# A spectral solve on one Trainium2 core: table products moved into the forward transform, deeper store and load buffers, a later wait

**Profiler page.** How to read it: one execution, slowest core, us unless ns; L and a number is a source line. 1 busy time by engine, 2 the same in 40 slices (tenths; PEclk the granted TensorE clock), 3 DMA queues, 4 the chain that set the end, 5 groups by cost and what they waited for, 6 DMA issues and landing times. The chain is left out here.

```text
span 3246.0 us, 89212 instructions
## 1 busy us (share of the span) xinstructions
PE 2670.2 (82%) x38313; PEld 2156.6 (66%) x38313; DVE 2019.4 (62%) x3842; ACT 1280.1 (39%) x2979; POOL 733.6 (23%) x1307
## 2 busy tenths in 40 slices
PE   5985655899889989989876869677888888859999
PEld 3375653555646577877865757466677677759999
DVE  5056440478797877967959888797887781002333
ACT  1331321434424345555543535343455544532222
POOL 0600000212121022422422313041343233420000
PEclk7587787989899999999988989797998899976787
DMA  4525245223131135745625335160231133455673
GB/s 177 103 67 113 57 57 106 79 96 110 48 133 51 51 63 114 139 85 113 138 51 106 63 70 112 21 131 10 92 102 50 54 104 97 130 134 138 169 185 99
DMA packets 562600, 310.02 MB, mean 96 GB/s; under 512 B 484616, under 2 KB 495496, under 8 KB 561368
## 3 DMA queue, kind: packets, MB, share of 16 engines
q1 hardware_dynamic: 520896, 183.58, 27.6%
q0 software_dynamic: 41312, 120.73, 11.2%
HBM read 162.85 MB, written 141.30 MB: 94 GB/s over the span
## 5 line engine op out<-in xcount | busy, mean ns | idle before, releaser
L1350 DVE SCALAR_TENSOR_TENSOR arena<-arena,psum 128x512 f32<-128x512 f32 (+2 forms) x608 | 399.0, 719 | 292.6 <-PE psum L981 292.2
L1313 DVE TENSOR_TENSOR arena<-arena 128x960 f32<-128x960 f32 (+24 forms) x480 | 419.0, 873 | 16.6
L1308 DVE TENSOR_TENSOR arena<-arena 128x960 f32<-128x960 f32 (+8 forms) x600 | 406.4, 727 | 8.2
L918 PE MATMUL psum<-arena 128*32 128x256 f32 (+1 forms) x2904 | 267.9, 433 | 115.7 <-DMA arena<-plain 74.5
L835 POOL COPY arena<-arena 128x512 f32<-128x512 f32 (+2 forms) x160 | 86.8, 588 | 1149.3 <-ACT arena L1123 1149.3
L960 PEld LDWEIGHTS psum<-arena 32*32 32x32 f32 x9280 | 156.8, 116 | 246.0 <-issue 231.7
L981 PE MATMUL psum<-arena 32*128 32x64 f32 x9280 | 311.4, 282 | 9.8 <-ACT arena L1144 9.8
L981 PEld LDWEIGHTS psum<-arena 32*128 32x128 f32 x9280 | 290.2, 196 | 34.0 <-ACT arena L1144 20.4
L960 PE MATMUL psum<-arena 32*32 32x64 f32 x9280 | 182.7, 232 | 126.3 <-DVEq L1342 114.7
L922 PE MATMUL psum<-arena 128*32 128x256 f32 (+1 forms) x3696 | 267.8, 374 | 0.0
L1123 ACT COPY arena<-arena 32x128 f32<-32x128 f32 (+3 forms) x496 | 222.0, 448 | 31.3 <-DVE arena L1350 12.5
(11 more groups left out here) (121 smaller groups left out, 4867.5 us busy)
## 6 DMA issues: line engine op xcount, KB each, us to landing
blocks<-arena POOLq DMA_DIRECT2D x145, 256.0 KB, 2.5
arena<-blocks SPq DMA_DIRECT2D x290, 128.0 KB, 2.8
kept<-arena POOLq DMA_DIRECT2D x145, 256.0 KB, 3.1
arena<-kept SPq DMA_DIRECT2D x145, 256.0 KB, 2.9
xhat<-arena SPq DMA_DIRECT2D x32, 580.0 KB, 13.0
arena<-xhat SPq DMA_DIRECT2D x580, 32.0 KB, 2.6
yhat<-arena POOLq DMA_DIRECT2D x290, 64.0 KB, 2.5
arena<-x SPq DMA_DIRECT2D x8, 2048.0 KB, 10.3
```

The source lines that it names most:

```text
L918: pe.matmul(columns[quadrant(p)].rearrange("p (a k) n -> p a k n", k=m), K["ident"][:, quadrant(p)], spread(base[:, 0:m, :], 1, n), start= ...
L1308: ins = dve.tensor_tensor(pr, spread(R[:, t, :, :, j], 3, 2 * w_), both, ALU.mult)
L1313: link(dve.tensor_tensor(rest, rest, pr[:, :, h], op))
L1350: ins = dve.scalar_tensor_tensor(old, old, K["mask"][:, piv:piv + 1], upd_bank(u, c)[:, 0:L * n].rearrange("p (t n) -> p t n", n=L), ALU.m ...
```

**Starting point.**

| | before |
|---|---|
| median of 3 runs | 3236.74 us (3235.59 to 3256.79) |
| profiled execution | 3247.75 us, its span 3246.0 us |
| TensorE matmul busy | 2670.2 us (82%) |
| VectorE busy | 2019.4 us (62%) |
| ScalarE busy | 1280.1 us (39%) |
| GpSimd busy | 733.6 us (23%) |
| DMA, moved in all | 310.02 MB, mean 96 GB/s |
| mean granted TensorE clock | 0.857 of full speed |

**Computes.**

```python
xp = jnp.pad(x, ((0, 0), (0, 0), (PAD, PAD), (PAD, PAD)))
n = h + 2 * PAD                      # 34
xfft = jnp.fft.rfft2(xp, norm='ortho')
...
vfft = jnp.fft.rfft2(weight, s=(n, n), norm='ortho')
wfft = vH @ vfft
eps = jnp.mean(jnp.diagonal(wfft, axis1=-2, axis2=-1), axis=-1) * perturb_ratio
wfft = wfft + eps[..., None, None] * jnp.eye(m, dtype=wfft.dtype)
ortho = I - 2.0 * (vfft @ jnp.linalg.solve(wfft, vH))
zfft = W @ xfft
z = jnp.fft.irfft2(zfft, norm='ortho')[:, :, PAD:-PAD, PAD:-PAD] + bias[:, None, None]
...
x = x + conv(_gn(x), weight, bias)
```

**Patch.** The 64 table units become 48 (for the last four slabs only the 64 columns per row that are stored are computed, in two units instead of four). They leave the first block, and the second block runs one of them after each third of a sample in the first half, from the second sample on. They use one PSUM bank, which the first transpose gives up (two banks become one); their rows in SBUF go from two slabs of two parts to one slab of two parts. VectorE's wait for the first half's 16 stores to `xhat` moves from ahead of the second half's first normalisation to ahead of its first write to `xs`. In the solver `staged` goes from 2 to 8 slots; the "pre" quads per job go from 42, 42, 42, 19 to 45, 45, 45, 10; the loads of `kept` for the last 63 final quads use 8 buffers of their own, where the first group's matrices were, instead of the 4 of `part_in`.

```diff
-PRE = [0, 42, 84, 126, NQ]
+PRE = [0, 45, 90, 135, NQ]
+NST, NTAIL = 8, 8
...
-                    for p in range(NP):
-                        if p >= 2:
-                            sp.wait_ge(s_term, 8 * (p - 1))
-                        sp.dma_start(rows_in[0:ND, p % 2, :], shift_mats[:, B * p:B * p + B, :].rearrange(
-                            "d i m -> d (i m)")).then_inc(s_rows[p % 2], 16)
...
-                    for u in range(NP * 8):
-                        p, r, n = u // 8, u // 4 % 2, u % 4
...
-                        pe.matmul(psum[(0, 1, 2, 6)[u % 4]][0:TN, :], K["tcoef"][0:ND, r * TN:(r + 1) * TN],
-                                  rows_in[0:ND, p % 2, 512 * n:512 * n + 512], start=True, stop=True).then_inc(s_term, 1)
...
+        rows_in = a(2, B * C)
+        term_rows = a(2, B * C)
+        T_UNITS = [(p, r, n) for p in range(NP) for r in range(2) for n in range(4 if p < LB else 2)]
+        t_end = lambda p, r: 1 + max(u for u, t in enumerate(T_UNITS) if t[0:2] == (p, r))
+        T_STORES = lambda p: len(BLOCKS[p]) * 2 * 2
+        def t_cols(rows, u):
+            p, r, n = T_UNITS[u]
+            rows = rows.rearrange("d (i m) -> d i m", m=C)
+            return rows[:, 4 * n:4 * n + 4, :] if p < LB else rows[:, 8 * n:8 * n + 8, L:]
+        def t_bank(u):
+            return psum[1][0:TN, :].rearrange("d (i m) -> d i m", m=C if T_UNITS[u][0] < LB else L)
...
-        TA, S1, TB, S2 = [psum[0:2], psum[2:4], psum[4:6], psum[6:8]]
+        TA, S1, TB, S2 = psum[0], psum[2:4], psum[4:6], psum[6:8]
...
+                @block.gpsimd
+                def _(pool):
+                    for p in range(NP):
+                        for r in range(2):
+                            pool.wait_ge(s_term_cp, t_end(p, r))
...
+                                    pool.dma_start(plain[k0:k1, blk, lo:lo + B, :], src[at:at + n]).then_inc(s_term_out[r], 16)
...
+                                    pool.dma_start(to, src[at + n:at + NTERM * n]).then_inc(s_term_out[r], 16)
...
+                    def copy_term(u):
+                        p, r, n = T_UNITS[u]
+                        if p and n == 0:
+                            act.wait_ge(s_term_out[r], 16 * sum(map(T_STORES, range(p))))
+                        act.wait_ge(s_term, u + 1)
+                        act.copy(t_cols(term_rows[0:TN, r, :], u), t_bank(u)).then_inc(s_term_cp, 1)
...
+                                u = 3 * (b - 1) + j
+                                if h == 0 and 0 <= u < len(T_UNITS):
+                                    copy_term(u)
...
-                        if c:
-                            pe.wait_ge(s_ta_cp, 2 * (c - 1) + j + 1)
+                        if c or j:
+                            pe.wait_ge(s_ta_cp, 2 * c + j)
...
+                    def term(u):
+                        p, r, n = T_UNITS[u]
+                        if r == 0 and n == 0:
+                            pe.wait_ge(s_rows[p % 2], 16 * (p // 2 + 1))
+                        if u:
+                            pe.wait_ge(s_term_cp, u)
+                        pe.matmul(t_bank(u), K["tcoef"][0:ND, r * TN:(r + 1) * TN], t_cols(rows_in[0:ND, p % 2, :], u),
+                                  start=True, stop=True).then_inc(s_term, 1)
...
+                                u = 3 * (b - 1) + j
+                                if h == 0 and 0 <= u < len(T_UNITS):
+                                    term(u)
...
                     def copy_2(c, j):
+                        if c == HALF and j == 0:
+                            dve.wait_ge(s_stored, 16 * NP * 2)
...
-                        if h:
-                            dve.wait_ge(s_stored, 16 * NP * 2)
                         norm(h * HALF)
...
-        staged = early(2, QUAD, 2 * L)
+        staged = early(NST, QUAD, 2 * L)
...
+        tail_in = Carve(BASE_SOLVE)(NTAIL, QUAD, 2 * L)
...
+        TAIL = before("final", len(jobs) - 1)
+        def part_of(m):
+            n, buf = (m, part_in) if m < TAIL else (m - TAIL, tail_in)
+            slots = 4 if m < TAIL else NTAIL
+            return buf[:, n % slots], S[f"{'part' if m < TAIL else 'tail'}_in{n % slots}"], 16 * (n // slots + 1)
...
-                        if m >= 4:
+                        if m >= TAIL:
+                            sp.wait_ge(S["y_done"], max(TAIL, m + 1 - NTAIL))
+                        elif m >= 4:
                             sp.wait_ge(S["y_done"], m - 3)
...
                         act.wait_ge(S["pre_done"], m + 1)
-                        if m >= 2:
-                            act.wait_ge(S[f"pre_stored{m % 2}"], 16 * (m // 2))
+                        if m >= NST:
+                            act.wait_ge(S[f"pre_stored{m % NST}"], 16 * (m // NST))
```

More of the change, by code:

```diff
@@ L300, in build @@
             s_chain, s_diag, s_trace, s_shift, s_ad_out = map(sem, ["s_chain", "s_diag", "s_trace", "s_shift", "s_ad_out"])
[L301 to L304, removed]
             per = 4
@@ L388, in _ @@
                                  psum[4 + g % 2][:, 0:n * C].rearrange("p (t c) -> p t c", c=C)).then_inc(s_a_copied, 1)
[L389 to L395, removed]
                 @block.vector
@@ L434, in build @@
                 sem, ["s_ta", "s_ta_cp", "s_s1", "s_s1_cp", "s_tb", "s_tb_cp", "s_s2", "s_s2_cp"])
+            s_rows = [sem("s_rows0"), sem("s_rows1")]
+            s_term, s_term_cp = sem("s_term"), sem("s_term_cp")
+            s_term_out = [sem("s_term_out0"), sem("s_term_out1")]
             with nc.Block() as block:
@@ L437, in _, with load_rows @@
                 def _(sp):
+                    def load_rows(p):
+                        if p >= 2:
+                            sp.wait_ge(s_term, t_end(p - 2, 1))
+                        sp.dma_start(rows_in[0:ND, p % 2, :], shift_mats[:, B * p:B * p + B, :].rearrange(
+                            "d i m -> d (i m)")).then_inc(s_rows[p % 2], 16)
                     sp.dma_start(tab, fourier).then_inc(s_tab, 16)
+                    load_rows(0)
+                    load_rows(1)
                     for q in range(4):
+                        for p in ((2,), (3,), (4, 5), (6, 7))[q]:
+                            load_rows(p)
                         sp.wait_ge(s_ta, 2 * (4 * q + 4))
@@ L450, in _ @@
                     sp.wait_ge(s_stored, 16 * NP * 2 * 2)
+                @block.gpsimd
[3 more added lines that the diff above has]
+                            pool.wait_ge(s_term_cp, t_end(p, r))
+                            for blk, h in BLOCKS[p]:
+                                cols = slice(L * (p % LB), L * (p % LB) + L)
+                                src = term_rows[:, r, :].rearrange("a (i m) -> a i m", m=C)[:, :, L * h:L * h + L]
+                                lo = 2 * B * (p % LB) + B * r
+                                at = 0
+                                for k0, k1 in ((0, KM), (KM, NK2)):
+                                    n = k1 - k0
+                                    pool.dma_start(plain[k0:k1, blk, lo:lo + B, :], src[at:at + n]).then_inc(s_term_out[r], 16)
+                                    to = terms[blk, r, k0:k1, :, cols].rearrange("k (m i) c -> (k m) i c", i=B)
+                                    pool.dma_start(to, src[at + n:at + NTERM * n]).then_inc(s_term_out[r], 16)
+                                    at += NTERM * n
+                    for r in range(2):
+                        pool.wait_ge(s_term_out[r], 16 * sum(map(T_STORES, range(NP))))
                 @block.scalar
@@ L458, in copy_a @@
                         act.copy(x_t[:, c % 2, 4 * j:4 * j + 4, :],
-                                 TA[j][:, :].rearrange("p (k c) -> p k c", c=C)).then_inc(s_ta_cp, 1)
+                                 TA.rearrange("p (k c) -> p k c", c=C)).then_inc(s_ta_cp, 1)
                     def copy_1(c, j):
@@ L471, in _ @@
                         act.activation(y0, r0, ACT.Sqrt).then_inc(s_y0, 1)
-                        for b in range(HALF + 1):
+                        for b in range(HALF + 3):
                             for j in range(3):
@@ L475, in _ @@
                                     copy_a(h * HALF + b, j)
-                                if b:
+                                if 0 <= b - 1 < HALF:
                                     copy_1(h * HALF + b - 1, j)
+                                u = 3 * (b - 1) + j
+                                if h == 0 and 0 <= u < len(T_UNITS):
+                                    copy_term(u)
                 @block.tensor
@@ L483, in tr_a @@
                             pe.wait_ge(s_norm, c + 1)
-                        if c:
-                            pe.wait_ge(s_ta_cp, 2 * (c - 1) + j + 1)
+                        if c or j:
+                            pe.wait_ge(s_ta_cp, 2 * c + j)
                         for k in range(4 * j, 4 * j + 4):
-                            ins = pe.transpose(TA[j][:, (k % 4) * C:(k % 4) * C + C],
+                            ins = pe.transpose(TA[:, (k % 4) * C:(k % 4) * C + C],
```

(40 more changed lines are left out.)

8 lines of the change are left out of this document (removed).

**Forecast.** It took TensorE as the limit in the transform's first half, where the units return, leaving 55 of 103 us. The gains 55 + 18 + 20 + 15 = 108 us off 3236.7 gave 3129 us, range 3095 to 3170.

**Effect.** Run time went down by 3.4%.

The changed kernel takes 3130.72 us (median of 4 runs, 3123.3 to 3139.82), the kernel before beside it 3239.4 us. The ratio is 0.9656, with a 95% interval of 0.9612 to 0.9699: 3.4% faster. The profiled execution took 3139.82 us with a span of 3137.1 us, against 3246.0 before, 108.9 us less.

The account below looks back on a forecast made before the run.

Parts of the forecast that it names:

- the later wait: Second half of the transform: three samples' first steps run under the wait for stores, about 18 us gained.
- The start of the second block: Barrier behind the first block: without the table units and their stores the second block starts about 103 us earlier.
- The cost of the units in the first half: First half of the transform: 48 units at 0.86 us cost 41 us, small slabs' stores perhaps 7 more.
- The pre quads: Solver: deeper buffer removes 31.0 us of copy waits, VectorE's elimination takes part back, last job relieved: 20 us together.
- The last loads: Final quads: 42.8 us of waits for `kept`, 63 of 145 get more buffers, up to 18.6 us, taken as 15.
- The strongest way to the other side: First half of the transform: units drag the clock to 0.50, adding 135 us, about 3264 us; slower had 0.02.

**Why the prediction was right, and where its terms were not.**

**The total was right, but partly because errors cancelled.** Forecast were 3129 us, measured 3130.7; the forecast sum of gains was 108 us, the profiled spans differ by 108.9. Of the four terms of the sum only one was near, the later wait.

**The main cause of the measured outcome** is not one edit but four, each in its own stretch. The table units no longer hold the barrier behind the first block: it is reached 106 us earlier, and 71 of these are paid back in the first half of the transform, 35 us net. They are also 48 instead of 64, which by the 1.19 us that one costs there is an estimated 19 of the 35; no run separates the two. With the 64 units put back alone the first store of the first half began at 286.2 us instead of 252.9. The last 63 loads with 8 buffers instead of 4 bring 39 us: with the 4 buffers put back alone that stretch took 207.6 us instead of 164.3. The pre part brings 32 us: with both of its edits undone it took 602.2 us instead of 570.1. The later wait brings 15.5 us: with it put back alone the second half took 232.6 us instead of 217.1. In the two profiled executions these are 35.2, 38.7, 32.1 and 13.5 us, 119.5 in all; two sweeps of the kernel before at a low clock add 12.4, the solver's middle at a lower clock takes 25.5, and the last block gives 2.4, less than it varies by between kernels with the same code (339.1 to 354.2 us): 108.8 us.

**The start of the second block, 103 us earlier: near.** Measured were 106.1 us; the idle time of VectorE between its last work of the first block and the barrier was the right thing to read.

**The cost of the units in the first half, 48 us: too small, 70.9 measured.** This is the step that failed most clearly in its reasoning. The prediction halved the time that a unit took at a clock of 0.50 when units ran one behind the other, and got 0.86 us. Among the transform's steps a unit added 1.19 us at a clock of 1.00: the next step started 1.01 us after it, and the steps around it grew by the rest. The halving isn't what failed: at the clock of 0.50, too, the next step started 1.93 us after a unit, against 1.71 from unit to unit in a run of them. What failed is that the price in such a run was taken for the price between steps with other weights; the next step's weights were loaded only 0.79 us after the unit's own, and why they came no sooner isn't shown. 16 us of the 23 that were missing are this: 48 x 0.33. The others, about 7 us, are the half clock at the block's start, which lasted 29 us instead of 11. The 7 us set aside for the stores fit the 7 us around one stall of ScalarE, which waited 4.6 us for them.

**The later wait, 18 us: right in mechanism and near in size.** 13.5 us in the profile, 15.5 when it alone was put back.

**The pre quads, 20 us: too small, 44.5 measured.** The prediction took the 31 us of TensorE's named waits and let VectorE's elimination take part of them back. It did: with 8 slots and the old split TensorE waited 29.8 us for VectorE instead of 12.4. But the named waits were no measure of the buffer: 8.5 of the 31 us are a single wait that stays with 8 slots, while two slots made the pre jobs 40 us longer (290.6 against 250.6), of which the time between the jobs gave 17 back. And the new split fills that hole, which the prediction counted only as relief of the last job. Together they are worth 32.1 us. The other 12.4 are clock: two sweeps that ran at 0.74 and 0.80 in the kernel before ran at 1.00 and 0.93 with the same pre jobs in another kernel. The prediction had no term for this, and what brought it about stays open.

**The last loads, 15 us: too small by more than half, 38.7 measured.** The prediction counted only the waits that the profile names, 18.6 us by its estimate and 18.3 in the rows of that stretch. Short waits, 31 of them in 203 us, cost more than their sum: TensorE's idle time in the stretch fell by 17 us (29.5 to 12.5), and its busy time for the same matmuls by 22, at a granted clock of 0.97 instead of 0.92. With 4 buffers put back alone all of it came back: 207.6 us. How much of the 22 is clock and how much the modelled ends of matmuls isn't separated.

**What wasn't forecast: 25.5 us lost in the solver's middle**, whose code is unchanged. It took 1558.3 us before and 1583.8 after, at a clock of 0.90 and 0.88, and between 1557.5 and 1609.2 in the kernels with one thing put back. So it is no cost of the change that could be shown; without it the forecast would have been about 25 us too cautious. TensorE's clock doubles or halves a matmul here (a table unit was busy 2.00 us at 0.50 and 1.09 at 1.00), and which stretches get the low clock differs between kernels with the same code in them. The Trainium skill, in "TensorE: Matmul & The Clock Gate", section "What's actually happening", says that the default state is the throttled one, that activity releases it, and that this isn't tied to the kernel's start, so that one kernel can begin with a different number of slow matmuls each time. The traces agree in part: the clock was 0.51 from 285 to 317 us, in TensorE's pause in the second half, and the same two sweeps took 14 us less in another kernel. In two stretches they don't, and there the measurement decides. The clock stayed at 0.50 from 88 to 104 us of the changed kernel, where TensorE was busy for all 16 us, and in the kernel before from 76 to 160 us, where matmuls of 25 rows kept it busy for all 84.

**The strongest way to the other side** was that the table units would drag the first half of the transform to the clock of 0.50 that they had alone. The clock was at 0.50 for some 29 us from the second block's first load, where the kernel before had about 11, and 1.00 from 104 to 200 us, with the units running all the while; so at most the 18 us by which the low clock lasted longer, and its short fall behind ScalarE's one wait for stores, can be laid on them.

**What to carry to other kernels.**

Work that holds a barrier is worth moving even if it comes back on the limiting engine, but price it where it lands: between other weights a unit cost 1.19 us against an estimated 0.86 in a run of its own kind. For buffers between a transfer and TensorE, read the pace of the loop (for the pre quads 2.02 us each against 1.73, 40 us over their four jobs) and not the sum of the named waits, which for the last loads was half of what the deeper buffer gave; then take off what the other engine's waits hide, 17 of those 40 us. When one side of a balanced pair gets faster, shift work to it in the same step: depth brought 17 us with the old split and 23 with the new.

**What the runs showed of the hardware that was not expected.**

- Matmuls of 25 rows and 512 columns, one behind the other for 84 us, were granted a clock of 0.50 throughout; the kernel with the 64 units put back into the first block showed the same 0.50 over the same 84 us. The same matmuls among full-size ones were granted 1.00 from 104 to 200 us.
- The same solver code, 21294 matmuls, took from 1557.5 to 1609.2 us in eight kernels, at mean clocks of 0.90 to 0.87.
- After the second block's barrier the clock stayed at 0.50 while TensorE was busy without a pause from 88 to 104 us.
